# A graph network's second scatter as products with count matrices: spans of 500 destinations in place of 250

## The diff under test

A span covers four stores (500 destinations) in place of two; the last of 13 spans has two. A product is up to 500 columns wide, a piece is loaded for four stores, and the ring has 4 places of twice the size. Credit and the least gain of a run are counted in the old width. While more than one finished run (before: two) waits for its addition, the addition is put into the order before a new run begins.

```diff
-DN = 2 * GD
-SPANS = N_NODES // DN
-PS = 8
-
-SPLIT = 12
+HALVES = 4
+DN = HALVES * GD
+SPANS = -(-STORES // HALVES)
+PS = 4
+
+SPLIT = 6
...
-EAGER_SPANS = SETS[EAGER] // 2
+EAGER_SPANS = SETS[EAGER] // HALVES
...
+def span_sets(e):
+    return range(HALVES * e, min(HALVES * e + HALVES, STORES))
+
+
 def span_end(e):
-    return DN * e + DN
+    return GD * span_sets(e).stop
+
+
+def span_nodes(e):
+    return slice(DN * e, span_end(e))
+
+
+def cost_of(e, c):
+    return tiles_of_cut(c) * len(span_sets(e)) // 2
...
-            if ready and stored[2 * e + 1] + 4 <= u:
-                gain = FINE[upto(e)] - FINE[summed[e]]
+            if ready and stored[span_sets(e)[-1]] + 4 <= u:
+                gain = (FINE[upto(e)] - FINE[summed[e]]) * len(span_sets(e)) // 2
...
-                while len(waiting) > 2:
+                while len(waiting) > 1:
                     order.append(("dense", waiting.pop(0)[1]))
...
-            if credit >= CT:
+            if credit >= 2 * CT:
...
-                    credit -= tiles_of_cut(pieces[-1][1])
+                    credit -= cost_of(*pieces[-1][0:2])
                 else:
-                    credit = min(credit, 2.0 * CT)
+                    credit = min(credit, 4.0 * CT)
...
-                    sp.wait_ge(s_store[s], 16 * (e + 1))
+                    sp.wait_ge(s_store[s], 16 * len(range(s, span_sets(e).stop, 2)))
...
-                run_sum = sums(r)[0:D, 0:DN]
+                nodes = span_nodes(e)
+                run_sum = sums(r)[0:D, 0:nodes.stop - nodes.start]
...
-                    rows = piece[:, q % PS, :, i * GD:(i + 1) * GD]
+                    rows = piece[:, q % PS, 0:len(span_sets(e)), i * GD:(i + 1) * GD]
                     for part in range(3):
-                        mm = pe.matmul(sums(r)[0:D, 0:DN], parts[:, FINE[c] + i, part, :], rows,
+                        mm = pe.matmul(sums(r)[0:D, 0:len(span_sets(e)) * GD], parts[:, FINE[c] + i, part, :], rows,
                                        start=(first and i == 0 and part == 0),
                                        stop=(last and i == tiles_in(c) - 1 and part == 2))
```

More of the change, by code:

```diff
@@ L106 @@
 assert REM > 0 and UT * D <= 512 and EARLY <= GS and NW * WD == N_NODES
-assert NT % CT == 1 and len(TAILS) == 1 and SETS[-1] == STORES and STORES % 2 == 0 and STORES * GD == N_NODES
+assert NT % CT == 1 and len(TAILS) == 1 and SETS[-1] == STORES and STORES * GD == N_NODES
 assert CUTS - 1 == next(c for c in range(CUTS) if FINE[c] == NT - 2) and FINE[CUTS - 2] == NT - 4
@@ L332, in build @@
         piece_raw = sb("piece_raw", [P, PS * CT * DN // 2])
-        piece = piece_raw[:].bitcast(BF16).rearrange("p (s h n) -> p s h n", s=PS, h=2)
+        piece = piece_raw[:].bitcast(BF16).rearrange("p (s h n) -> p s h n", s=PS, h=HALVES)
         hots_raw = sb("hots_raw", [P, 2 * BP * (P + KC)])
@@ L573, in is_apart @@
         def is_apart(k):
-            return apart[k // 2] is not None
+            return apart[k // HALVES] is not None
         def tiles_in(c, cuts=FINE):
@@ L749, in load_piece @@
                 cols = slice(FINE[c] * GD, FINE[c + 1] * GD)
-                sp.dma_start(piece[:, q % PS, :, 0:tiles_in(c) * GD],
-                             counts_hbm[2 * e:2 * e + 2, :, cols].rearrange("h b n -> b h n")
+                sets = span_sets(e)
+                sp.dma_start(piece[:, q % PS, 0:len(sets), 0:tiles_in(c) * GD],
+                             counts_hbm[sets.start:sets.stop, :, cols].rearrange("h b n -> b h n")
                              ).then_inc(s_piece[q % PS], 16)
@@ L817, in _ @@
                     ahead = min(item[1] + PS, len(pieces))
-                while loaded < ahead and 2 * pieces[loaded][0] + 2 <= stores_sent:
+                while loaded < ahead and span_sets(pieces[loaded][0]).stop <= stores_sent:
                     load_piece(loaded)
@@ L1413, in dense @@
                 e, q, is_apart, takes = runs[r]
-                run_sum = sums(r)[0:D, 0:DN]
-                high = upper[:, (e - SPLIT) * DN:(e - SPLIT) * DN + DN] if e >= SPLIT else None
+                nodes = span_nodes(e)
+                run_sum = sums(r)[0:D, 0:nodes.stop - nodes.start]
+                high = upper[:, nodes.start - SPLIT * DN:nodes.stop - SPLIT * DN] if e >= SPLIT else None
                 if is_apart:
@@ L1418, in dense @@
                 else:
-                    total = sumT[0:D, e * DN:e * DN + DN]
+                    total = sumT[0:D, nodes]
                     dve.wait_ge(s_base, span_chunk(e) + 1)
@@ L1652, in add_counts @@
                 for t in reversed(range(tiles)):
-                    if f < CUTS - 1 and (SETS[c] + t) // 2 >= EAGER_SPANS:
+                    if f < CUTS - 1 and (SETS[c] + t) // HALVES >= EAGER_SPANS:
                         continue
```

## The program it belongs to

```python
def layer0(x_feat, bases, src, dst):              # gelu is the exact one
    h = gelu(x_feat @ W_pre + b_pre)
    aggr = segment_sum(h[src] * bases, dst, 6250)
    x = x_feat + aggr
    return x + gelu(gelu(x @ W1 + b1) @ W2 + b2)

def layer1(x, src, dst):
    deg = segment_sum(ones, dst, 6250)
    dinv = rsqrt(maximum(deg, 1.0))
    h = x @ W_lin.T + b_lin
    agg = segment_sum(h[src] * (dinv[src] * dinv[dst])[:, None], dst, 6250)
    return relu(agg + x @ W_root.T + b_root)

x = layernorm(x + layer0(x, edge_attr_96, src, dst))
x = layernorm(x + layer1(x, src, dst))
```

## Where the time went without the edit

| what | value |
|---|---|
| time, median of 3 runs | 1583.35 us (1569.57 to 1606.55) |
| profiled execution: time, span | 1589.87 us, 1588.1 us |
| mean granted TensorE clock | 0.812 |
| busy in the span: TensorE / its weight loads | 1079.7 us / 898.0 us |
| busy: VectorE / ScalarE / GpSimd | 749.2 / 534.0 / 808.1 us |
| products of counts (L1576, 250 columns) | 3453 recorded, 454.4 us, 526.4 to 1541.7 us |
| additions into `sumT` and `upper` (L1432) | 135 of 411 ns, 38 of 410 ns |
| loads of pieces | 250 of 250 KB, 38 of 125 KB, 25 of 187.5 KB |
| last pair counted | 988 us |

### Profiler output for the unedited kernel

The page is one execution under the profiler, slowest core; times in us unless marked ns, Lnnn a source line. Parts: engine busy times, 40 slices in busy tenths (PEclk is TensorE's granted clock), DMA queues, the critical chain, the costliest instruction groups (busy, mean ns, idle before and its releaser), DMA issues. The chain is left out here.

```text
span 1588.1 us, 21117 instructions
## 1 busy us (share of the span) xinstructions
PE 1079.7 (68%) x7410; PEld 898.0 (57%) x8088; DVE 749.2 (47%) x1476; ACT 534.0 (34%) x1006; POOL 808.1 (51%) x908
## 2 busy tenths in 40 slices
PE   3545655556664766776876878688787756738887
PEld 3533433334342554665665766687677656638777
DVE  8435645456555445555544645123324333233556
ACT  0225544455464345454444445010011011010115
POOL 7455655556555454555554545455455446455002
PEclk9867766777776887888897988788888988858889
DMA  7225554454454546566675766566665655535543
GB/s 220 71 63 195 174 188 135 143 191 146 142 187 140 179 155 195 176 208 203 196 220 181 238 188 210 166 169 182 172 190 166 171 148 136 149 89 153 142 101 78
DMA packets 185720, 260.24 MB, mean 164 GB/s; under 512 B 68650, under 2 KB 163882, under 8 KB 179018
## 3 DMA queue, kind: packets, MB, share of 16 engines
q1 hardware_dynamic: 158328, 215.58, 43.0%
q0 software_dynamic: 26992, 42.82, 11.5%
q10 hardware_dynamic: 290, 0.44, 0.1%
HBM read 173.12 MB, written 85.62 MB: 163 GB/s over the span
## 5 line engine op out<-in xcount | busy, mean ns | idle before, releaser
L882 POOL DMA_INDIRECT gath<-table_h,srcs x806 | 763.3, 947 | 663.9 <-DVE msg L1310 430.4
L1576 PE MATMUL bank_q<-piece_raw,early_late 128*96 128x250 bf16 x3453 | 454.4, 287 | 99.1 <-issue 54.8
L1576 PEld LDWEIGHTS bank_q<-piece_raw,early_late 128*96 128x96 bf16 x3453 | 402.9, 131 | 38.6 <-issue 34.7
L972 ACT CAST counts_raw<-bank_q 128x490 bf16<-128x490 f32 x300 | 185.6, 619 | 349.2 <-remote 142.7
L1554 PE MATMUL bank_q<-hots_raw 128*128 128x245 bf16 x626 | 146.2, 322 | 208.7 <-ACT counts_raw L972 115.6
L1310 DVE TENSOR_TENSOR msg<-gath,edges_ps 128x480 f32<-128x480 f32 x166 | 107.7, 649 | 379.2 <-ACT edges_ps L1026 343.3
L972 ACT CAST counts_raw<-bank_b 128x490 bf16<-128x490 f32 x300 | 186.3, 621 | 106.6 <-remote 38.8
L1026 ACT COPY edges_ps<-edg 128x480 f32<-128x480 f32 x166 | 95.9, 578 | 308.7 <-DVE msg L1310 260.9
L1554 PE MATMUL bank_b<-hots_raw 128*128 128x245 bf16 x624 | 144.7, 320 | 70.0 <-ACT counts_raw L972 46.3
L1554 PEld LDWEIGHTS bank_q<-hots_raw 128*128 128x128 bf16 x626 | 46.6, 105 | 246.6 <-ACT counts_raw L972 144.7
L1408 DVE TENSOR_TENSOR hots_raw<-counters,kb 128x1960 bf16<-128x1960 bf16 (+1 forms) x157 | 182.4, 1162 | 0.0
(11 more groups left out here) (226 smaller groups left out, 678.7 us busy)
## 6 DMA issues: line engine op xcount, KB each, us to landing
counts_hbm<-counts_raw SPq DMA_DIRECT2D x50, 1531.2 KB
piece_raw<-counts_hbm SPq DMA_DIRECT2D x250, 250.0 KB
edg<-in_edge SPq DMA_DIRECT2D x166, 240.0 KB
gath<-table_h,srcs POOLq DMA_INDIRECT x806
piece_raw<-counts_hbm SPq DMA_DIRECT2D x38, 125.0 KB
piece_raw<-counts_hbm SPq DMA_DIRECT2D x25, 187.5 KB
counts_raw<-counts_hbm SPq DMA_DIRECT2D x4, 625.0 KB
table_h<-stage SPq DMA_DIRECT2D x12, 192.0 KB
```

What stands on the lines that cost most here:

```text
L882: pool.indirect_dma_start(gath[0:k, u % GS * UT + j, :], None, table[0], bass.IndirectOffsetOnAxis(ap=srcs[0:k, t:t + 1], axis=0)).then_in ...
L972: act.copy(counts[:, k % 2, :, i * WD:(i + 2) * WD].rearrange("p a (w n) -> p a w n", w=2), counted).then_inc(s_kept, 1)
L1576: mm = pe.matmul(sums(r)[0:D, 0:DN], parts[:, FINE[c] + i, part, :], rows, start=(first and i == 0 and part == 0), stop=(last and i == til ...
```

## Measured

New time over old: 0.9714, so faster.

The changed kernel takes 1536.15 us (median of 10 runs) beside 1598.07 us for the kernel before (10 runs): ratio 0.9714, 95% interval 0.9652 to 0.9775, so about 46 us or 2.9% less. This ratio compares only the runs within 1.5% of the fastest of their kernel, nine of the changed one and three of the one before; the medians are 61.9 us or 3.9% apart, so 46 us is the cautious figure. The profiled executions have spans of 1525.8 and 1588.1 us, 62.3 us apart.

A forecast was written before the change was run, and what follows sets the result against it. From about 526 us on no engine was taken as saturated; TensorE's one fixed order ends each stretch. Savings of 10 + 4 + 5 less 5 lost, about 14 us, gave 1569 us, 8 times in 10 between 1528 and 1606 us.

The forecast's parts named there:

- The products themselves gain almost nothing: Products on TensorE: 250 columns take 107 ns, so 500 should take about 214 ns, half as many, twice as long.
- 10 to 15 us from waits for the addition and on issue: TensorE's waits of 39.9 us for the bank-freeing addition and 54.8 us on issue: fewer runs give 10 to 15 us back.
- More products in the counting stage, about 4 us: While pairs are counted, wider runs fit some 60 more products, taking 8 us from the end, perhaps half kept.
- 5 us lost to pieces that hold TensorE twice as long: A piece holds TensorE 2.6 us in place of 1.3 us, delaying pairs and edge sums: about 5 us lost.
- 1625 us if the copying of counts starves: Strongest opposing case: doubled pieces leave copying of counts idle 1.3 us each, edge units likewise: about 1625 us; no own chance.
- One 5 us of the saved side: A saving of 5 us in the forecast's sum, listed there beside 10 and 4 without naming its source.
- the few us for weight loads: TensorE's weight loads that still show: estimated at a few us at most for all of them.
- faster by over 2%: Whole kernel: one of three forecast outcomes, chance 0.32, beside 0.53 within 2% and 0.15 slower by over 2%.

## Looking back

### Why the direction was right and the gain three times as large

**What happened.** The main cause of the gain is that TensorE has fewer instructions to work off. This is shown by two variants of the changed kernel that gave it as many as before, while runs and additions stayed half as many: the ratio to the kernel before went from 0.9714 to 0.9921 (each product as two of half the width) and to 0.9989 (3757 semaphore instructions added). The traces tell the other half. Half as many runs took TensorE's waits for the additions that end them from 64.3 to 14.5 us; 22.4 and 2.8 us of these stand on the page as waits on issue, but end right behind the addition that TensorE's next weight load waits for. In the two variants these waits stayed gone, and slow stretches of TensorE took their place. So fewer ends of runs gave back time, and the shorter program is what let the kernel keep it.

A slow stretch is one in which TensorE starts instructions 0.7 us or a multiple of it apart, whether products have 250 or 500 columns. Counted here are idle times on issue of 0.25 us or more from 990 us on. Left out are those that end within 0.45 us behind the instruction that raises the semaphore waited for; the rest, where less than 6 us apart, are one stretch, and stretches with under 0.7 us idle are left out. The program comes in blocks of 16,384 bytes, so their number tells its length.

| kernel | blocks | slow stretches, idle | waits for additions that end runs | ratio to the kernel before (95%) |
|---|---|---|---|---|
| changed | 49 | 5, 29.1 us | 14.5 us | 0.9714 (0.9652 to 0.9775) |
| changed, each load of a piece in two | 49 | 7, 37.2 us | 17.7 us | 0.9651 (0.9586 to 0.9715) |
| changed, one weight load more per product | 56 | 18, 64.2 us | 8.0 us | 0.9751 (0.9695 to 0.9806) |
| changed, each product as two of 250 columns | 62 | 17, 75.8 us | 1.0 us | 0.9921 (0.9876 to 0.9966) |
| the same, with hardly any traffic of pieces | 62 | 15, 74.9 us | 1.0 us | 0.9930 (0.9893 to 0.9967) |
| changed, 3757 semaphore instructions more on TensorE | 64 | 18, 83.5 us | 0.7 us | 0.9989 (0.9952 to 1.0026) |
| before | 62 | 8, 36.1 us | 64.3 us | 1 |

Each row is one profiled execution for the counts and several runs for the ratio. Among the variants of the changed kernel the time rises with the length of TensorE's program, and the idle time in slow stretches with it. The kernel before stands apart: as long a program, few slow stretches, and long waits for the addition. From before to after these two columns together fall by 56.8 us, where the profiled executions are 62.3 us apart.

The row with 64 blocks is the strongest: instructions that touch neither the array nor a weight took the whole gain back, 1611.84 us beside 1614.08 us. An estimated 5 us of that is the slower start of products of 500 columns.

By the Trainium skill ("Runtime: NRT & Kernel Launch", Instruction fetch mechanics) an engine's program arrives in blocks of 16 KiB, 256 instructions, and crossing a block is mostly hidden. The block size agrees with the trace (62 packets of 16,384 bytes before the change). Whether crossing one costs something here, no run shows, because the slow stretches do not lie at a fixed place of a block. With the semaphore instructions added, 12 of them began between 1089 and 1311 us, 13 to 249 recorded instructions behind the fetch before. The kernel before has 8 stretches and 30 fetches from 990 us on.

**"The products themselves gain almost nothing": right at full pace, wrong for the kernel.** The prediction took the cost of a product from a row of them at full pace (107 ns for 250 columns, so 214 ns for 500), and 213 ns were measured. The price of half as many instructions was put at a few us, and that term was far too small. Measured by splitting the products again, it is 0.9921 - 0.9714 = 2.1 points of 1598 us, about 33 of the 46 us, and it sits in the slow stretches.

**10 to 15 us from waits for the addition and on issue: the right waits, too small a size.** By the page's names the waits in front of products fell by 54 us together: on issue 54.8 to 30.1 us, for the addition 39.9 to 10.8 us. Most of the fall on issue is the addition too: the idle times of that name that end right behind an addition fell from 22.4 to 2.8 us, 19.6 of the 24.7 us. But this time was not simply given back: with products split and half as many runs, 0.8% were left against the kernel before, 13 us by 1598 us, with an interval from 0.3 to 1.2%. This part also holds what the altered schedule gave.

**More products in the counting stage, about 4 us: it held in kind.** Between 500 and 900 us there were 980 products of the old width in place of 932; 48 more, where 60 were expected. What they were worth was not measured.

**5 us lost to pieces that hold TensorE twice as long, and 1625 us if the copying of counts starves: neither is seen as a loss.** TensorE's waits for those copies fell from 115.6 to 108.3 us on the one bank and from 46.3 to 20.6 us on the other. The stage up to the last pairs became 24 us shorter. The waits for messages at the edge units rose by 24.7 us, and no run tells whether longer pieces have a part in that.

**The sum.** 14 us were forecast and 46 measured (62 by the medians of all runs). One 5 us of the saved side has no line of its own in the working; only the few us for weight loads can be meant. The time of 1536 us lay in the range because that had been left wide, not because the terms were right; faster by over 2% had a chance of 0.32.

**What stays open.** Why TensorE falls into slow stretches. It is not the traffic of the pieces: with loads cut from 215.57 to 144.59 MB the time stayed at 0.993. Nor do they begin with a fetch: with 64 blocks, fetches fell at 1180, 1203 and 1220 us, and stretches began at 1191, 1209 and 1229 us. A slow delivery of instructions is a guess that no run shows. Why the kernel before has 8 stretches and the one with split products 17, with 62 blocks each, is open as well. In the six waits for the addition that the page before calls issue, TensorE's signal for its last product came 1.8 to 4.9 us after that product's recorded end, so some of the same slowness may stand behind them. One weight load more per product cost only 0.4 points, within the noise, so the price per instruction is not shown to be even. And a short program with all the old run ends was not built, so how much the shorter program alone would give is not known.

### What to carry to other kernels

Before an idle time on issue is taken for the engine's own, look up in the kernel what its next instruction waits for: in the kernel before, six such times, 22.4 us, were waits for an addition. Where the rest comes in bursts inside a run of instructions that wait for nothing, count the engine's instructions, before columns and bytes. In an unrolled program, half as many instructions of twice the width can pay even though the stream of columns is no faster; measure it by adding instructions that do nothing. The price of one more instruction is hardly seen in a stretch at full pace. And a wait that a change removes is only a gain if nothing else takes its place.

### What the runs showed of the hardware

- Products of 250 and 500 columns in a row start 107 and 213 ns apart at a granted clock of 1.00.
- TensorE's slow stretches start instructions 0.7 us apart at their densest, with 250 as with 500 columns. From 990 us on there were 8 of them with 30 blocks fetched before the change, 5 with 21 after it, and 18 with 32 when semaphore instructions were added.
- 3757 semaphore instructions cost about 2.8 points (0.9989 against 0.9714), 44 us by 1598 us or 12 ns each, though 928 of 1367 starts at a clock of 1.00 stayed 205 to 216 ns apart.
- The granted clock fell after TensorE had slowed, not before: 1.00 at 1130 us with 5 products in 2 us, 0.50 at 1134 us, 1.00 again from 1148 us. It fell to 0.50 in or right behind 7 of the 8 slow stretches from 990 us on before the change, and 4 of the 5 after it.
